# Two-group expert layer: one group's rows gathered and added on GpSimd during the other, its scatters held, its weights brought in pieces

**Profile.** The page is one execution under the profiler, slowest core; times in us unless marked ns, Lnnn a source line. Parts: engine busy times, 40 slices in busy tenths (PEclk is TensorE's granted clock), DMA queues, the critical chain, the costliest instruction groups (busy, mean ns, idle before and its releaser), DMA issues. The chain is left out here.

```text
span 4615.7 us, 116344 instructions
## 1 busy us (share of the span) xinstructions
PE 3609.3 (78%) x41174; PEld 1874.5 (41%) x41175; DVE 2608.8 (57%) x5435; ACT 2085.7 (45%) x3984; POOL 1170.8 (25%) x2331
## 2 busy tenths in 40 slices
PE   5599999999999998501877945540879799589999
PEld 3222232223222322400645623430767566344578
DVE  5588888888888887440211257458245343434333
ACT  0088888888888887300433412320600122253322
POOL 3412222222222220237000076510633133111000
PEclk8799999999999999755988967555955699799999
DMA  1000000000000006423345333344722200320153
GB/s 45 7 7 6 6 6 6 6 6 5 7 6 5 6 7 226 113 85 111 112 144 154 118 104 125 115 128 127 257 74 75 69 9 1 112 101 0 36 191 128
DMA packets 270431, 328.42 MB, mean 71 GB/s; under 512 B 35680, under 2 KB 188512, under 8 KB 270304
## 3 DMA queue, kind: packets, MB, share of 16 engines
q1 hardware_dynamic: 237536, 284.94, 19.3%
q0 software_dynamic: 12288, 33.57, 2.2%
q10 hardware_dynamic: 20480, 8.40, 0.7%
HBM read 181.59 MB, written 135.79 MB: 69 GB/s over the span
## 5 line engine op out<-in xcount | busy, mean ns | idle before, releaser
L867 DVE TENSOR_REDUCE att_maxes<-att_ps_m 128x1 f32<-128x512 f32 x2048 | 1308.3, 686 | 231.8 <-PE att_ps_m L711 224.5
L822 ACT ACTIVATE att_prob<-att_ps_s 128x512 f32<-128x512 f32 x2048 | 1105.5, 599 | 223.2 <-PE att_ps_s L721 210.6
L721 PE MATMUL att_ps_s<-att_q_t,att_k_t 99*128 99x512 bf16 x2048 | 687.6, 386 | 8.7 <-ACT att_prob L822 7.9
L732 PE MATMUL att_ps_o<-att_prob,att_v_h 128*32 128x512 f32 x4096 | 546.4, 605 | 0.7 <-ACT att_prob L822 0.7
L709 PE MATMUL att_ps_m<-att_k_t,att_q_t 48*128 48x512 bf16 x1024 | 399.1, 390 | 16.1 <-DVE att_maxes L867 11.4
L711 PE MATMUL att_ps_m<-z_sb 48*128 48x512 bf16 x1024 | 399.4, 390 | 0.0
L1435 DVE TENSOR_TENSOR experts_h<-experts_gs,experts_ps_g 128x128 f32<-128x128 f32 x192 | 55.3, 288 | 528.3 <-ACT experts_gs L1416 388.1
L709 PEld LDWEIGHTS att_ps_m<-att_k_t,att_q_t 48*128 48x128 bf16 x1024 | 94.7, 92 | 610.2 <-DVE att_maxes L867 509.7
L620 POOL CAST att_max_parts<-att_neg_max 128x4 bf16<-128x4 f32 x128 | 24.9, 195 | 1155.6 <-DVE att_neg_max L874 1155.6
L721 PEld LDWEIGHTS att_ps_s<-att_q_t,att_k_t 99*128 99x128 bf16 x2048 | 157.7, 96 | 281.3 <-ACT att_prob L822 134.2
L1388 PE MATMUL experts_ps_g<-w_gu,experts_x_t 128*128 x768 | 223.0, 414 | 53.5 <-issue 33.9
(11 more groups left out here) (353 smaller groups left out, 6594.4 us busy)
## 6 DMA issues: line engine op xcount, KB each, us to landing
slots_x<-zeros SPq DMA_DIRECT2D x97, 256.0 KB, 3.2
experts_xs<-slots_x SPq DMA_DIRECT2D x48, 512.0 KB
slots_y<-experts_y SPq DMA_DIRECT2D x48, 512.0 KB
logits_t<-sstat_logit SPq DMA_DIRECT2D x64, 256.0 KB
xf_t<-logits_t SPq DMA_DIRECT2D x8, 2048.0 KB
proj<-comb_pr SPq DMA_DIRECT2D x8, 1600.0 KB
mix_pr<-proj SPq DMA_DIRECT2D x32, 400.0 KB
w_d<-in_L_ffn_wd SPq DMA_DIRECT2D x2, 4096.0 KB, 23.0
```

The source lines that it names most:

```text
L721: pe.matmul(ps_s[bank(p, i)][:, :], k_t[0:ROWS, p, tile * P:(tile + 1) * P], q_t[0:ROWS, p, chunk * W:(chunk + 1) * W], start=True, stop=T ...
L732: mm = pe.matmul(ps_o[i * VW:(i + 1) * VW, :], v_h[:, p, group * GK + i, :], prob[:, (j * GK + i) % (RING * GK), :], start=(group == 0), s ...
L822: nc.scalar.activation(prob[:, i % (RING * GK), :], ps_s[bank(p, i)][:, :], ACT.Exp, scale=SCALE).then_inc(expd.sem, 1)
L867: v.tensor_reduce(maxes[:, p, tile, c:c + 1], ps_m[bank(p, i)][:, :], X, ALU.max).then_inc(reduced.sem, 1)
```

**Timings so far.**

| | before |
|---|---|
| time, median of 3 | 4619.97 us (4619.23 to 4622.89) |
| profiled execution, its time | 4617.43 us |
| profiled execution, its span | 4615.7 us |
| PE busy | 3609.3 us (78%) |
| DVE busy | 2608.8 us (57%) |
| ACT busy | 2085.7 us (45%) |
| POOL (GpSimd) busy | 1170.8 us (25%) |
| granted TensorE clock, mean | 0.856 |
| HBM read, written | 181.59 MB, 135.79 MB |

**Reference program.**

```python
def _moe_group(x2, router_w, wg, wu, wd, top_k):          # 32 experts, top_k = 2
    scores = softmax(x2 @ router_w)
    expert_weights, expert_indices = lax.top_k(scores, top_k)
    ...                                                   # sort the (token, choice) pairs by expert
    xs = x2[tok]
    gate = lax.ragged_dot(xs, wg, group_sizes)
    up = lax.ragged_dot(xs, wu, group_sizes)
    ys = lax.ragged_dot(silu(gate) * up, wd, group_sizes)
    return zeros_like(x2).at[tok].add(ys * weight_of_each_pair)

out0 = _moe_group(x2, router_w0, wg0, wu0, wd0, 2)
out1 = _moe_group(x2, router_w1, wg1, wu1, wd1, 2)
x = x + (out0 * 2 + out1 * 2) / 4                         # x2 is layernorm(x)
```

**Change tried.** The gate and up weights of group 0 are issued by SyncE after the loads of `route`, not ahead of them. In `slots`, the positions are computed before the tiles' experts and the weights of the pairs, and GpSimd issues the first 14 scatters of group 0 in that stage. The scatters of group 1 wait until 20 tiles of group 0 have passed their second transpose; after them GpSimd loads the down weights of group 1 into `z_sb`, whose rows are no longer needed. Group 1's gate and up weights come in eight chunks of four experts, with the first row loads between them; every expert now has at least one tile, so that tile t needs no expert beyond t, and TensorE takes the first 33 rounds of group 1 in straight-line code with a wait at each chunk's first tile. During group 1, GpSimd gathers group 0's rows (six buffers), scales them and adds them into `x_sb` itself; `comb` gathers only group 1's two rows per token.

```diff
@@ def staged
-def staged(eng, n, *stages, first=0, unroll=2):
-    lag = len(stages) - 1
+def staged(eng, n, *stages, first=0, unroll=2, alone=None):
+    lag = len(stages) - 1 if alone is None else alone
...
-    for r in range(lag + unroll * passes, n + lag):
+    for r in range(lag + unroll * passes, n + len(stages) - 1):
         peeled(r)
@@ phase_route, SyncE
             staged(sp, N, load)
+            load_gate_up(sp, w_gu, *first_experts[:2], w_landed)
@@ phase_slots, VectorE: place, pos first; then tile_expert, then weight
-            did(v.tensor_scalar(tiles_f[:, :], ps_n[:, 0:GE], float(P - 1), None, ALU.add))
+            did(v.tensor_scalar(tiles_f[:, :], ps_n[:, 0:GE], 1.0, float(P - 1), ALU.max, ALU.add))
...
+            did(v.tensor_copy(pos[:, :, :, :], pos_f[:, :, :, :]), "pos")
@@ phase_slots, GpSimd
+            pool.wait_ge(step, n["pos"])
+            scatter_tokens(pool, 0, 0, SCATTERS_EARLY, xn_sb, pos, slots_x, scattered[0])
...
+SCATTERS_EARLY = 14
+CHUNK = 4
+BACKS = 6
+LOOPS_RUNNING = 20
@@ phase_experts, SyncE
-            if g:
-                load_gate_up(sp, w_gu, wg, wu, w_landed)
-            sp.dma_start(w_d[:, :, :], wd.rearrange("e h d -> h e d")).then_inc(down_landed, 16)
+            if not g:
+                sp.dma_start(w_d[:, :, :], wd.rearrange("e h d -> h e d")).then_inc(down_landed[g], 16)
+
+            def load_chunk(c):
+                own = slice(c * CHUNK, (c + 1) * CHUNK)
+                for k in range(KD):
+                    for i, w in enumerate((wg, wu)):
+                        sp.dma_start(w_gu[:, k, own, i, :],
+                                     w[own, k * P:(k + 1) * P, :].rearrange("e p h -> p e h")).then_inc(chunk_landed[c], 16)
...
+                if g and isinstance(t, int) and t < 2:
+                    for c in range(1) if t == 0 else range(1, E // CHUNK):
+                        load_chunk(c)
@@ phase_experts, GpSimd
-                for to in range(G):
-                    scatter_tokens(pool, to, xn_sb, pos, slots_x, scattered[to])
-                pool.wait_ge(scattered[G - 1], 16 * SCATTERS)
+                scatter_tokens(pool, 0, SCATTERS_EARLY, SCATTERS, xn_sb, pos, slots_x, scattered[0])
+
+                pool.wait_ge(h_t_ready.sem, h_t_ready.at(LOOPS_RUNNING))
+                scatter_tokens(pool, 1, 0, SCATTERS, xn_sb, pos, slots_x, scattered[1])
+                pool.wait_ge(scattered[1], 16 * SCATTERS)
+                pool.dma_start(next_w_d[:, :, :], next_down.rearrange("e h d -> h e d")).then_inc(down_landed[1], 16)
+                return
+
+            def fetch(i):
+                t, k = divmod(i, TOPK)
+                if i >= BACKS:
+                    pool.wait_ge(back_added, i - BACKS + 1)
+                pool.indirect_dma_start(out=back[:, i % BACKS, :], out_offset=None, in_=slots_y[0:SLOTS + P, :],
+                                        in_offset=bass.IndirectOffsetOnAxis(ap=pos[:, t, 0, k:k + 1], axis=0)
+                                        ).then_inc(back_landed[i % BACKS], 16)
+
+            def add(i):
+                t, k = divmod(i, TOPK)
+                pool.wait_ge(back_landed[i % BACKS], 16 * (i // BACKS + 1))
+                pool.tensor_scalar(back[:, i % BACKS, :], back[:, i % BACKS, :], weight[:, t, 0, k:k + 1], None,
+                                   ALU.mult).then_inc(back_scaled, 1)
+                pool.wait_ge(back_scaled, i + 1)
+                if i:
+                    pool.wait_ge(back_added, i)
+                pool.tensor_tensor(x1_sb[:, t, :], back[:, i % BACKS, :], x1_sb[:, t, :], ALU.add).then_inc(back_added, 1)
+
+            for i in range(SCATTERS + BACKS - 1):
+                if i < SCATTERS:
+                    fetch(i)
+                if i >= BACKS - 1:
+                    add(i - BACKS + 1)
+            pool.wait_ge(back_added, SCATTERS)
@@ phase_experts, TensorE
+                if g and isinstance(t, int) and t < E and t % CHUNK == 0:
+                    pe.wait_ge(chunk_landed[t // CHUNK], 16 * 2 * KD)
...
-            staged(pe, N, turn_x, gate_up, turn_h, go_down, unroll=2 * GT)
+            staged(pe, N, turn_x, gate_up, turn_h, go_down, unroll=2 * GT, alone=E + 1 if g else None)
@@ phase_combine
-    NY = G * TOPK
+    NY = TOPK
...
-                    fetch(t + 1, 0, 11)
+                    fetch(t + 1, 0, 4)
                 root(t, norm_z, 0, root_z)
                 if more:
-                    fetch(t + 1, 11, 15)
+                    fetch(t + 1, 4, 7)
                 root(t, norm_h, 1, root_h)
                 if more:
-                    fetch(t + 1, 15, GT * NY)
+                    fetch(t + 1, 7, GT * NY)
@@ two_layers
-            w_d = held(ctx, "w_d", [P, E, D])
+            w_d = [held(ctx, "w_d", [P, E, D]), z_sb]
```

More of the change, by code:

```diff
@@ L909, with phase_route @@
 SLOTS = SLOT_TILES * P
-def phase_route(nc, sems, x, o_sb, out_w, out_b, routers, x1_sb, xn_sb, lg_sb, top_val, top_idx, ident):
+def phase_route(nc, sems, x, o_sb, out_w, out_b, routers, x1_sb, xn_sb, lg_sb, top_val, top_idx, ident,
+                w_gu, first_experts, w_landed):
     N = NT // GT
@@ L1092, in _, with phase_slots @@
             staged(v, N, normalise, top)
-def phase_slots(nc, sems, lg_sb, top_val, top_idx, weight, pos, tile_expert):
+def phase_slots(nc, sems, lg_sb, top_val, top_idx, weight, pos, tile_expert, xn_sb, slots_x, scattered):
     TE = SLOT_TILES + 1
@@ L1111, in phase_slots @@
         work = ph.sb("work", [P, NT, G, E])
+        place = ph.sb("place", [P, NT, G, E])
         gap = ph.sb("gap", [P, NT, G, TOPK])
@@ L1200, in _ @@
                 did(v.tensor_scalar(starts[:, g, :], starts[:, g, :], float(P), float(g * (SLOTS + P)), ALU.mult, ALU.add))
+            settle()
+            NB = 512 // GE
+            v.wait_ge(counted, 2)
+            for i, ps in enumerate(ps_w):
+                did(v.tensor_tensor(place[:, i * NB:(i + 1) * NB, :, :].rearrange("q t g e -> q t (g e)"),
+                                    ps[:, :].rearrange("q (t e) -> q t e", t=NB),
+                                    starts[:, :, :].rearrange("q g e -> q (g e)").unsqueeze(1).to_broadcast([P, NB, GE]),
+                                    ALU.add))
+            settle()
+            for r in range(TOPK):
+                did(v.tensor_tensor(hot[r][:, :, :, :].rearrange("q t g e -> q (t g e)"),
+                                    hot[r][:, :, :, :].rearrange("q t g e -> q (t g e)"),
+                                    place[:, :, :, :].rearrange("q t g e -> q (t g e)"), ALU.mult))
+            settle()
+            for r in range(TOPK):
+                did(v.tensor_reduce(pos_f[:, :, :, r:r + 1].rearrange("q t g a -> q (t g) a"),
+                                    hot[r][:, :, :, :].rearrange("q t g e -> q (t g) e"), X, ALU.add))
+            settle()
+            did(v.tensor_copy(pos[:, :, :, :], pos_f[:, :, :, :]), "pos")
             for g in range(G):
@@ L1209, in _ @@
             did(v.tensor_scalar(tile_expert[:, :, :], count_f[:, :, :], float(E - 1), None, ALU.min))
[L1211 to L1217, removed]
+            v.wait_ge(exped, 2)
+            did(v.tensor_reduce(total[:, :, :, :].rearrange("q t g a -> q (t g) a"),
+                                work[:, :, :, :].rearrange("q t g e -> q (t g) e"), X, ALU.add))
             settle()
[L1219 to L1222, removed]
+            did(v.reciprocal(inverse[:, :, :, :].rearrange("q t g a -> q (t g) a"),
+                             total[:, :, :, :].rearrange("q t g a -> q (t g) a")))
             settle()
-            for r in range(TOPK):
-                did(v.tensor_reduce(pos_f[:, :, :, r:r + 1].rearrange("q t g a -> q (t g) a"),
-                                    hot[r][:, :, :, :].rearrange("q t g e -> q (t g) e"), X, ALU.add))
+            did(v.tensor_scalar(inverse[:, :, :, :].rearrange("q t g a -> q (t g a)"),
+                                inverse[:, :, :, :].rearrange("q t g a -> q (t g a)"), 1.0 / G, None, ALU.mult))
             settle()
-            did(v.tensor_copy(pos[:, :, :, :], pos_f[:, :, :, :]), "pos")
+            did(v.tensor_tensor(weight[:, :, :, :].rearrange("q t g k -> q (t g) k"),
+                                gap[:, :, :, :].rearrange("q t g k -> q (t g) k"),
+                                inverse[:, :, :, :].rearrange("q t g a -> q (t g) a").to_broadcast([P, NT * G, TOPK]),
+                                ALU.mult))
             settle()
@@ L1262, in _, with scatter_tokens @@
             pool.nop().then_inc(made, 1)
[L1265 to L1270, removed]
+            pool.wait_ge(step, n["pos"])
+            scatter_tokens(pool, 0, 0, SCATTERS_EARLY, xn_sb, pos, slots_x, scattered[0])
+def scatter_tokens(pool, g, first, last, xn_sb, pos, slots_x, scattered):
+    for i in range(first, last):
+        t, r = divmod(i, TOPK)
+        pool.indirect_dma_start(out=slots_x, out_offset=bass.IndirectOffsetOnAxis(ap=pos[:, t, g, r:r + 1], axis=0),
```

(40 more changed lines are left out.)

**After the run.** The edit saved 2.4% of the run time.

The changed kernel takes 4507.82 us (median of 8 runs, 4506.04 to 4513.09), against 4619.15 us before in the same sessions: a ratio of 0.976, 95% interval 0.975 to 0.9771. That is 111 us less, where 170 were forecast. The profiled execution has a span of 4501.2 us, 114.5 us less.

A forecast was written before the change was run, and what follows sets the result against it. No single engine was taken to bound these stages; waits do, and the change shortens five in series. The terms sum to 25 + 17 + 65 + 28 + 35 = 170 us, to 4450 us, range 4405 to 4520.

The forecast's parts named there:

- The held scatters: Group 0: holding group 1's scatters until loops run gives 70 us back, less perhaps 5 us of contention: 65 us saved.
- The strongest way to the other side: Group 1: straight-line rounds meet gathers at 25 us a tile, 200 us longer, about 4650 us; chance of slower 0.04.
- The sum over tokens: `comb`: with 64 gathers instead of 128, VectorE and half-clock TensorE become the limit: 35 us saved of 230.
- Between the groups: TensorE's nearly 50 us stand shrinks to 8 us; third row load's stall costs 10 to 15 us: 28 us saved.
- Start of the projection stage: Start of `route`: group 0's weights, issued after the route loads, no longer delay the projection weights: about 25 us saved.
- Early scatters: `slots`: fourteen scatters at 1.25 us each move beside VectorE's remaining work: 17 us saved.
- GpSimd's work beside the second group: Group 1: 64 gathers and adds at roughly 2.8 us, 180 us, just fit beside its 96 tiles.

**Why the prediction was right in direction and range, and where its sum failed.**

The change took 111 us off 4619 us, and the main cause is the summing stage, in which GpSimd now gathers half as many rows: with the first group's 64 gathers put back into that stage, the kernel took 47 us more. Next come the first group's weights, issued behind the loads of the projection stage: with them ahead again, it took 33 us more. The third place is read from the traces and not from a run that undid it: between the groups TensorE now stands 8.9 us instead of 49.5, of which 20.0 us are lost again within the second group. These three make 101 of the 111 us (the first two are uncertain by 9 to 10 us each). Of the forecast's five terms one, of 65 us, brought nothing. The other four came out 12 us too low, 8 us too low, 7 us too high and 10 us too high, which nearly cancels. The time stayed within the range of 4405 to 4520 us since the range was wide enough for the loss of that term: without it the sum is 4515 us.

**The held scatters (65 us expected, about 0 measured): this step failed.** The prediction read that TensorE was busy 8.4 of 50 us while the second group's scatters ran and 45.1 once they had ended, and took from it that scatters hurt only while the loops' first pass was under way. But no row showed running loops beside scatters, so none could tell the two readings apart. (Its stretch also ran on for 17 us behind the last scatter, and some six tiles passed in it, not eight.) The trace after does tell them apart: in loops that had passed 20 tiles TensorE is busy 8.67 of 50 us. With the hold alone taken out the ratio to the kernel before is 0.9756, with it 0.976. The stream costs some 66 to 72 us wherever it is put (the first group takes 282.9 us beside the dense scatters and 216.7 beside spaced ones, the second 303.1 beside dense gathers and 230.7 beside spaced ones).

**What the standstill is tied to.** To a back-to-back stream of indirect DMAs beside these expert tiles. Spaced to one per tile, the same 64 scatters let the first group take 216.7 us instead of 282.9, and the kernel 73 us less. Gathers, sent one per 1.25 us during the second group, with GpSimd's scaling and adding left out, slowed that group from 230.7 to 303.1 us. Scatters with a quarter of the bytes (36 GB/s) held TensorE as long as whole ones. So neither the direction, nor the bytes, nor the code being new to the engine matters, and the pace does. GpSimd's busy time does not: it is busy 43.6 of 50 us beside the spaced gathers, where TensorE is at full pace, and 37.8 beside the dense ones. What it is in TensorE that waits is not shown: matmuls are started in close groups, and what follows them sees them end 2.9 us (one) to 10.7 us (four) later. It comes late and goes late: TensorE keeps its pace beside the first eight scatters, and in the kernel before it was still held, busy 2.12 of 12 us, when GpSimd had stopped and DMA moved 1 GB/s. The Trainium skill, page "DMA: Bandwidth & Descriptors", section "SWDGE vs HWDGE vs iDMA", says that GpSimd computes the descriptors of such DMAs in software and appends them to rings in on-chip memory. That the cost goes by their pace and not by bytes agrees with a cause on that side; no run here shows that the rings are it.

In the summing stage of the kernel before, gathers did not hold TensorE's matmuls back: a group of eight transposes took 1.97 us there, with the next engine's copy starting 1.2 us after the group did. But the stream is not as dense there. The gathers start 1.25 us apart only for some seven at a time; with GpSimd's roots and one gather of 3.3 or 4.5 us among them, sixteen take 25 to 27 us, one per 1.6 us. So the pace may be what spares that stage, or its other matmuls; no run separates the two.

**The strongest way to the other side** (33 straight-line rounds meeting the gathers at 25 us a tile, 4650 us) had a real mechanism and a wrong condition. Straight-line code is not it, since loops are held just the same. What kept the standstill away is that GpSimd scales (0.94 us) and adds (0.72 us) between gathers, so that they come once in 3.07 us. With those two left out the time rose to 4581 us. A GpSimd that has more to do of its own between gathers is what kept TensorE running.

**The sum over tokens (35 us expected, 54.4 in the trace, 47 by the run that undid it): undersized.** The prediction took the next limit from busy shares, and the stage as 230 us long where it takes 255.0. It did not price that VectorE waited 38 us for GpSimd's root, queued behind gathers; with half the gathers 2.8 us of that wait are left.

**Between the groups (28 us expected, 20.6 measured).** The mechanism was as said: the gap shrank by 40.6 us, TensorE starting 8.9 us after the last tile where 8 were forecast, and the third row load waits behind 7 MB of weights in the same queue. That hole was 18.9 us and not 10 to 15. The weights alone make it as forecast: with no gathers in the second group it was 14.5 us, and that group took 226.1 us, against 210.8 before the change. The 4.6 us on top come with GpSimd's gathers, which the term left out; from 2360 to 2400 us the DMA engines are full.

**Start of the projection stage (25 us expected, 30 in the trace, 33 by the run that undid it): right, if a little small.** To the 22 us of earlier issue come some 8 us, most of them since issuing the projection weights took 6.42 us behind the 8 MB and takes 0.41 us now.

**Early scatters (17 us expected, 6.7 measured in the traces; no run isolates it).** The positions came 13.7 us earlier, but from there to the first tile it takes 7.0 us longer. Two of the early scatters took 4.20 and 3.73 us instead of 0.96; each ran beside a VectorE TENSOR_TENSOR of 3.38 us, while those beside TENSOR_REDUCE operations took their usual time. And 3 us went by at the border of the two stages.

**GpSimd's work beside the second group (180 us estimated): right.** It ran from 2358.9 to 2555 us, 196 us, and ended 39 us before the group's last tile.

**What to carry to other kernels.**

A standstill that ends when a stream ends says that the stream does it, and not that the moment does: before moving a stream, look for a stretch where it runs beside the same work in another phase, and if there is none, price the move at zero and take the spacing of the stream as the thing to try. Here a wait on the consumer's progress before each indirect DMA, in place of one wait before all of them, was worth 73 us, while the one wait was worth nothing that the times can tell. And where an engine both feeds data and answers small requests (a root, a reciprocal), count the time that the requests stand in its queue, not its busy share alone.

**What the runs showed of the hardware that was not expected.**

- 64 indirect DMAs of 128 rows, one per 1.25 to 1.27 us, hold TensorE at about 8.5 of 50 us in these tiles (8.38, 8.67, 8.37 and 8.71 in four kernels); at 22 or 23 per 50 us it is busy 44.3 us.
- The same held for scatters of 256 and of 64 columns and for gathers of 256 columns.
- The hold sets in some 10 us behind the first of them (8.37 of 10 us busy beside the first eight, then 2.76 of 10) and lasts 10 to 18 us beyond the last (2.12 of 12 us busy with GpSimd idle and DMA at 1 GB/s).
- ScalarE's and VectorE's operations kept their durations (0.28 to 0.37 us) meanwhile. The granted TensorE clock was 1.00 until TensorE was held, 0.74 in the first 10 us of it and then 0.50, its lower level of 1.2 GHz; it was 1.00 throughout in the spaced run's stretches above.
